# Attention sums turned in 32x32 blocks by VectorE instead of by TensorE, projection operands loaded already turned, and the last stage's loads and last sum rearranged

## The chip, the cores and the metric

The kernel runs on one core of a Trainium2 chip. The metric is the time of one execution in microseconds (us), taken as the median of several runs. The core has five engines that work in parallel and wait for each other by semaphores: TensorE (PE: matmuls, and transposes written as matmuls with an identity), VectorE (DVE), ScalarE (ACT), GpSimd (POOL) and SyncE (SP, which here only issues DMA transfers). A weight load of TensorE has its own row in the profile, PEld.

## What is computed

A transformer layer in float32. Attention over x of shape (2, 2048, 256) with 16 heads of 16 dimensions, a relative bias and a causal mask, then a residual and a layer norm; then a mixture of 48 experts in which each expert picks 128 of the 4096 tokens, and again a residual and a layer norm.

```python
q = (x @ WQ.T + bQ).reshape(b, t, N_HEADS, D_K).transpose(0, 2, 1, 3)     # k and v likewise
scores = jnp.einsum('bhqd,bhkd->bhqk', q, k) / jnp.sqrt(jnp.float32(D_K))
scores = scores + rel_bias.transpose(2, 0, 1)[None]
scores = jnp.where(causal[None, None], scores, -jnp.inf)
attn = jax.nn.softmax(scores, axis=-1)
out = jnp.einsum('bhqk,bhkd->bhqd', attn, v)
out = out.transpose(0, 2, 1, 3).reshape(b, t, d)
x = _layernorm(x + out @ WO.T + bO)
...
vals, idx = jax.lax.top_k(logits.T, cap)
out = jnp.zeros_like(xf).at[idx.reshape(-1)].add(y.reshape(-1, D))
x = _layernorm(x + out)
```

## The kernel before

The program is written out engine by engine; the order on each engine is the order of the Python loops, and every wait is by hand. There is no scheduler.

**Attention** (about 130 to 1100 us) runs over 8 groups of 4 heads (`group_pe`, `group_dve`). A group has 40 steps t, in four query blocks of 512 queries: block 0 has steps 0 to 3, block 1 steps 4 to 11, block 2 steps 12 to 23, block 3 steps 24 to 39. In a step TensorE makes four score tiles (L1492), adds a bias near the diagonal (L1506), and multiplies the exponentials of the step before by the values (L1545), summing into PSUM bank 6. ScalarE takes the exponentials (L795). In between TensorE also makes four tiles for the row maxima that will be needed 20 steps later (L1534), and VectorE reduces them (L993 with a bias, L997 without). These tiles go through a ring of three PSUM banks (`RING`), so TensorE's fourth maximum of a step waits until VectorE is done with the first (`ring_bank`). The last group makes no maxima after its step 19.

When a query block is complete, bank 6 holds its sums: on partition 32h + e the element e of head h (element 16 is the softmax's divisor), along the free axis the 512 queries. There are 32 such units. VectorE copies the bank to `o_sb` in the first step of the next block (`take_output`, L1014). In the step behind that TensorE turns `o_sb` by four 128x128 transposes (`turn_output`, L1557) into a bank of the ring, and VectorE divides it by the sums (`normalise`, L1021 and L1025) into `att`, which SP stores to `attended` with one DMA (`store_att`, L466). I name the four places of a group by the two steps concerned: **A** is steps 0 and 1 (block 3 of the group before), **B** steps 4 and 5, **C** steps 12 and 13, **D** steps 24 and 25. In B and D TensorE and VectorE also turn the row maxima there (L1551, L1010).

**Projection** works on 8 pairs of tiles, each in two halves u. SP loads the attended rows to `at_in` and the rows of x to `xr` (`load_tokens`, L556); TensorE turns `at_in` (`turn_attended`, L1564), the result is copied to `atT` (VectorE L1047 or ScalarE L812), TensorE multiplies by WO (`project_half`, L1572), VectorE adds x and bO (L1033) and takes means and variances. The first four pairs are done inside the last group's steps 28 to 36, one half per step (`early_pe`, `early_dve`); the others after the attention, from 1101 to 1142 us, where `norm1` on VectorE takes the sums, the statistics and the scaled rows (L1127) of one pair after the other, and TensorE turns these rows for the router (L1695, L1706). Then come the top-k search (DVE, to 1223 us) and the 48 experts (to 1495 us).

**The last stage.** The experts' outputs are added by indirect DMAs of POOL into two arrays in HBM, `summed_even` and `summed_odd`, in turn (L728). SP waits until both are complete, loads them in 8 chunks to `fin` and `fin_odd` (L619); POOL adds the two (L751), VectorE takes statistics (`fin_stats`, `fin_scales`), ScalarE normalises and SP stores.

Of the kernel before, what the change touches and what calls it, by code (L numbers as in the profile page):

```python
# [60 lines left out]
CHUNKS = TILES // FT  # L61
SETS = (0, 32, E)
# [66 lines left out]
def ring_places(g, shift):  # L129


    order = []
    for t in body_steps(g):
        if has_max(g, t):
            order += [(t, h) for h in range(HG)]
        if has_rows(g, t):
            order.append(("rows", t))
        if g != -1 and has_out(g, t):
            order.append(("out", t))
    return {key: ((r + shift) % 3, order[r - 3] if r >= 3 else 3 - r) for r, key in enumerate(order)}  # L140


BEFORE = ring_places(-1, 0)
FIRST = ring_places(0, len(BEFORE))
STEADY = ring_places(1, 0)
LAST = ring_places(GROUPS - 1, 0)
assert (len(BEFORE) + len(FIRST)) % 3 == 0 and len(STEADY) % 3 == 0
RING = (4, 5, 7)


def places_of(g):
    if not isinstance(g, int):
        return STEADY
    return {-1: BEFORE, 0: FIRST, GROUPS - 1: LAST}.get(g, STEADY)


def moe_layer(nc, x, WQ, bQ, WK, bK, WV, bV, WO, bO, table, Wr, W1, b1, W2, b2, out):
    ctx = ExitStack()
    with ctx:
# [6 lines left out]
        def dram(name, shape, dt):  # L166
# [11 lines left out]
        att_dram = dram("attended", [B, T, D], F32)  # L178
# [33 lines left out]
            pv_done o_copied o_turned recip_done att_done att_stored0 att_stored1  # L212
            at_loaded0 at_loaded1 xr_loaded0 xr_loaded1 at_turned at_copied y_ready std_done x1_done
# [5 lines left out]
            fin_bn fin_aggr fin_var fin_rstd fin_shift fin_std fin_done fin_done_v fin_stored""".split()  # L219
# [46 lines left out]
        with ExitStack() as st:  # L266
# [13 lines left out]
            att = sa("att", [P, 2, 4, HG * DK], F32)  # L280
# [88 lines left out]
        def _(sp):  # L369
# [201 lines left out]
            sp.wait_ge(att_stored[0], 16 * 16)  # L571
# [7 lines left out]
            sp.wait_ge(att_stored[1], 16 * 16)  # L579
# [49 lines left out]
        def _(pool):  # L629
# [125 lines left out]
        def _(act):  # L755
# [53 lines left out]
            def turn_attended(i):  # L809
                for u in range(2):  # L810
                    act.wait_ge(s["at_turned"], 2 * i + u + 1)
                    nc.scalar.copy(atT[:, u], ps[:, u, :]).then_inc(s["at_copied"], 1)  # L812

# [1048 lines left out]
```

## Time and profile before

| | us |
|---|---|
| median of 3 runs | 1539.04 (1538.87 to 1542.22) |
| the profiled execution, its own time | 1536.52 |
| span from its first to its last instruction | 1534.6 |
| TensorE busy | 1359.3 (89%) |
| VectorE busy | 1107.8 (72%) |
| ScalarE busy | 740.5 (48%) |
| GpSimd busy | 244.3 (16%) |

Of the chain of work that ended last, TensorE has 75% of the span and VectorE 13%. The span and the execution's own time differ by 1.9 us of start and end. The profile gives each instruction's start and duration on its engine; successive instructions of one engine overlap a little, so what an instruction costs its engine is read from the start of one to the start of the next, here called its slot.

### The profile page before, as it was taken

Reading aid. Unit: us, or ns where it says so; the run is one execution under the profiler, and the core shown is the slowest. Engines: PE = TensorE matmul, PEld = TensorE weight load, DVE = VectorE, ACT = ScalarE, POOL = GpSimd, SP = SyncE. Lnnn points to the kernel's source line nnn. Section 1 sums busy time; section 2 is a strip of 40 time slices with the busy share of each in tenths; the row PEclk is TensorE's granted clock in tenths of the full one; section 3 lists DMA queues with packets and bytes.
Section 4 is the critical chain, followed back from the end, with each engine's and each line's share of the span. In section 5 each row is a group of like instructions: output and inputs, shape, how many; then the busy total and the mean of one; then the engine's idle time right before and its main releaser. Section 6 shows DMA issues by size and latency. Waiting matters only on the chain.

```text
span 1534.6 us, 31306 instructions
## 1 busy us (share of the span) xinstructions
PE 1359.3 (89%) x12256; PEld 663.9 (43%) x12256; DVE 1107.8 (72%) x3416; ACT 740.5 (48%) x1196; POOL 244.3 (16%) x296
## 2 busy tenths in 40 slices
PE   8899999999999999999999999999960199999990
PEld 5453333333333323333332333333550199999980
DVE  5588778777777777787777878772479878863335
ACT  3333555565555556555456456556530044434444
POOL 4233000000000000000000000001120134444435
PEclk9999999999999999999999999999985599999995
DMA  7886433023243112212212200003369268989868
GB/s 216 256 265 224 102 93 93 9 81 79 75 133 72 47 59 68 67 60 68 67 60 49 86 4 7 9 5 95 106 220 362 90 194 234 250 242 246 237 156 332
DMA packets 157042, 196.34 MB, mean 128 GB/s; under 512 B 29408, under 2 KB 117376, under 8 KB 155808
## 3 DMA queue, kind: packets, MB, share of 16 engines
q1 hardware_dynamic: 147680, 181.76, 38.5%
q0 software_dynamic: 9216, 12.59, 4.0%
q8 instruction: 97, 1.59, 0.4%
q14 instruction: 49, 0.40, 0.1%
HBM read 149.75 MB, written 48.75 MB: 129 GB/s over the span
## 4 chain that ended last, share of the span: by engine, by line
PE 75%; DVE 13%; ACT 5%; DMA 2%; issue 2%; SPq 1%; POOL 1%; ACTq 0%; DVEq 0%; POOLq 0%
PE banks L1545 16%; PE banks L1534 14%; PE banks L1492 14%; PE banks L1788 12%; PE banks L1506 5%; ACT probs L795 4%; DVE dump L993 3%; PE banks L1803 3%; PE banks L1466 2%; DVE mpart L997 2%; PE banks L1572 2%; DVE top_i L1169 1%; DVE top_v L1167 1%; DMA q_split<-parts 1%; DVE logits L1171 1%
## 5 line engine op out<-in xcount | busy, mean ns | idle before, releaser
L795 ACT ACTIVATE probs<-banks 128x1024 f32<-128x1024 f32 (+3 forms) x640 | 538.3, 893 | 427.1 <-PE banks L1506 328.9
L993 DVE CUSTOM_DVE_ANT_0 dump<-banks,bq 128x512 f32<-128x512 f32 (+3 forms) x896 | 520.6, 631 | 142.5 <-PE banks L1534 140.5
L1534 PE MATMUL banks<-K,Q 96*128 96x512 bf16 (+3 forms) x1280 | 435.6, 350 | 16.6 <-DVE mpart L993 6.6
L1492 PE MATMUL banks<-Q,K 99*128 99x512 bf16 (+3 forms) x1280 | 401.0, 349 | 12.7 <-ACT probs L795 9.8
L1545 PE MATMUL banks<-probs,Vs 128*32 128x512 f32 (+3 forms) x2560 | 300.0, 541 | 0.2 <-ACT probs L795 0.2
L1534 PEld LDWEIGHTS banks<-K,Q 96*128 96x128 bf16 x1280 | 123.7, 97 | 318.3 <-DVE mpart L993 150.9
L997 DVE TENSOR_REDUCE mpart<-banks 128x1 f32<-128x512 f32 (+3 forms) x384 | 189.2, 550 | 53.4 <-PE banks L1534 52.9
L1788 PE MATMUL banks<-xgT,w 128*128 128x128 f32 x1536 | 195.2, 286 | 1.2 <-DVE xgT L1330 1.2
L1492 PEld LDWEIGHTS banks<-Q,K 99*128 99x128 bf16 x1280 | 122.8, 98 | 166.0 <-ACT probs L795 92.9
L1788 PEld LDWEIGHTS banks<-xgT,w 128*128 128x128 f32 x1536 | 186.1, 197 | 9.4 <-issue 9.4
L865 ACT ACTIVATE hid<-banks,b_c 128x128 f32<-128x128 f32 x384 | 109.8, 369 | 150.8 <-PE banks L1788 150.8
L652 POOL CAST m_parts<-negm 128x16 bf16<-128x16 f32 x32 | 6.3, 198 | 864.4 <-DVE negm L1003 864.4
L1506 PE MATMUL banks<-bk,flip 64*32 64x512 f16 (+3 forms) x3584 | 104.2, 301 | 0.0
L1545 PEld LDWEIGHTS banks<-probs,Vs 128*32 128x32 f32 x2560 | 50.3, 108 | 92.3 <-issue 86.2
L1330 DVE COPY xgT<-banks 128x256 f32<-128x256 f32 x48 | 20.3, 422 | 87.0 <-PE banks L1776 87.0
L993 DVE DVE_READ_ACCUMULATOR2_ANT mpart<- 128x1 f32 x896 | 74.5, 83 | 0.0
L1466 PE MATMUL banks<-xT,WT 128*128 128x512 f32 x128 | 61.5, 611 | 2.5 <-DVE rest L956 2.5
L1506 PEld LDWEIGHTS banks<-bk,flip 64*32 64x32 f16 x3584 | 31.0, 88 | 67.2 <-issue 64.4
L1736 PE MATMUL banks<-ident,top_v 128*128 128x128 f32 x2 | 0.7, 372 | 63.1 <-DVE rev L1184 63.1
L765 ACT ACTIVATE parts<-banks,bqk_s 128x512 bf16<-128x512 f32 x32 | 22.0, 688 | 67.3 <-PE banks L1466 38.6
L1803 PE MATMUL banks<-hid,w 128*64 128x128 f32 x768 | 52.5, 279 | 0.0
L715 POOL DMA_INDIRECT xg<-normed,idx_c x48 | 47.7, 994 | 22.8 <-issue 12.1
(171 smaller groups left out, 1080.5 us busy)
## 6 DMA issues: line engine op xcount, KB each, us to landing
w<-L_ffn_W SPq DMA_DIRECT2D x48, 1024.0 KB, 5.9
bq<-bias_wide SPq DMA_DIRECT2D x8, 2048.0 KB, 8.4
w<-L_ffn_W SPq DMA_DIRECT2D x48, 256.0 KB, 9.6
v_groups<-v_st SPq DMA_DIRECT2D x8, 1024.0 KB, 8.2
Vs<-v_groups SPq DMA_DIRECT2D x8, 1024.0 KB, 5.8
q_split<-parts SPq DMA_DIRECT2D x48, 128.0 KB
k_split<-parts SPq DMA_DIRECT2D x48, 128.0 KB
Q<-q_split SPq DMA_DIRECT2D x32, 192.0 KB, 3.0
```

Of the source, the lines that this page charges most:

```text
L715: nc.gpsimd.indirect_dma_start(out=xg[:, j % NBUF], out_offset=None, in_=x1_dram, in_offset=bass.IndirectOffsetOnAxis(ap=idx_c[:, j % NIDX ...
L795: nc.scalar.activation(probs[:, kt % 2, half, :, q0:QB], ps[:, 2 * half:2 * half + 2, q0:QB], ACT.Exp).then_inc(s["exp_done"], 1)
L865: nc.scalar.activation(hid[:, n % 2, j, :], ps[:, 2 + 2 * (n % 2) + j // 4, (j % 4) * P:(j % 4 + 1) * P], ACT.Gelu, bias=b1_c[:, n, j:j + ...
L993: V.tensor_tensor_reduce(out=dump[:, place, 0:width], in0=bank[:, 0:width], in1=bq_of[p][:, h, col:col + width][:, ::-1], scale=1.0, scala ...
L997: V.reduce_max(dst, bank[:, 0:width], AX.X).then_inc(s["max_done"], 1)
L1466: last = mm(ps[:, 2 + j % 2, :], lhsT=WT[:, j // 2, it, (j % 2) * P:(j % 2 + 1) * P], rhs=xT[:, n % 2, it, :], start=it == 0, stop=it == D ...
L1492: last = mm(ps[:, h, q0:QB], lhsT=Ks[p][0:ROWS + MROWS, h, kt * P:(kt + 1) * P], rhs=Qs[p][0:ROWS + MROWS, h, qb * QB + q0:(qb + 1) * QB], ...
L1506: last = mm(ps[k0:k0 + 32, h, q0:q0 + band], lhsT=flip[64 * (h % 2):64 * (h % 2) + 64, :], rhs=bk_of[p][64 * (h % 2):64 * (h % 2) + 64, h ...
L1534: mm(ring_bank(g, (t, h))[:, 0:(hi - lo) * P], lhsT=Qs[p][0:ROWS, h, i * P:(i + 1) * P], rhs=Ks[p][0:ROWS, h, lo * P:hi * P], start=True, ...
L1545: last = mm(ps[32 * h:32 * h + 32, 6, q0:QB], lhsT=Vs_of[p][:, kt, h, :], rhs=probs[:, kt % 2, h // 2, h % 2, q0:QB], start=kt == 0, stop= ...
L1788: last = mm(ps[:, 2 + 2 * (n % 2) + m // 4, (m % 4) * P:(m % 4 + 1) * P], lhsT=w1_of[w][:, sl, it, :].rearrange("p (c j) -> p c j", j=2)[: ...
L1803: last = mm(ps[64 * side:64 * side + 64, 1, h * P:(h + 1) * P], lhsT=w2_of[w][:, sl, j * KO:(j + 1) * KO], rhs=hid[:, n % 2, 2 * sl + j, : ...
```

## The change

`take_output` no longer copies bank 6 but turns it in 32x32 blocks on VectorE into `o_sb`: partition 32h + (query mod 32), and for each of the 16 blocks of queries 32 elements of the head. `normalise` takes the reciprocal and the product in place there and turns it back by a second block transpose into `att`, whose rows are now dimensions and whose columns are queries. `attended` in HBM is laid out by dimension ([B, D, T]), so `store_att` needs four DMAs, one per head, and `load_tokens` reads `atT` directly, in two DMAs per half; `atT` has a second buffer. `turn_output`, `turn_attended`, `at_in`, the copies to `atT` and the ring's places for outputs are gone; `ring_places` lists all groups in one order. In the last stage the first two even chunks are loaded as soon as the even array is complete, and of the last chunk POOL adds one half and VectorE the other.

```diff
             def store_att(g, hg, p, qb):
                 sp.wait_ge(s["att_done"], NQB * g + qb + 1)
-                sp.dma_start(
-                    att_dram[p, qb * QB:(qb + 1) * QB, bass.ds(hg * HG * DK, HG * DK)].rearrange(
-                        "(i p) n -> p i n", p=P), att[:, qb % 2]).then_inc(att_stored[qb % 2], 16)
+                for h in range(HG):
+                    row = (hg * HG + h) * DK
+                    sp.dma_start(att_dram[p, row:row + DK, qb * QB:(qb + 1) * QB], att[32 * h:32 * h + DK, qb % 2]
+                                 ).then_inc(att_stored[qb % 2], 16)
...
-                for dst, src, sm in ((at_in, att_dram, at_loaded[u]), (xr, x, xr_loaded[u])):
-                    sp.dma_start(dst[:, u], src[u].rearrange("(v r) n -> r v n", v=2)[i * P:(i + 1) * P]
-                                 ).then_inc(sm, 16)
+                for it in range(DT):
+                    sp.dma_start(atT[:, i % 2, u, it].rearrange("p (v c) -> p v c", v=2),
+                                 att_dram[u, it * P:(it + 1) * P].rearrange("p (v c) -> p v c", v=2)[
+                                     :, :, i * P:(i + 1) * P]).then_inc(at_loaded[u], 16)
+                sp.dma_start(xr[:, u], x[u].rearrange("(v r) n -> r v n", v=2)[i * P:(i + 1) * P]
+                             ).then_inc(xr_loaded[u], 16)
...
             def next_tokens(i):
                 for u in range(2):
-                    sp.wait_ge(s["at_turned"], 2 * (i - 1) + u + 1)
+                    wait(sp, s["y_ready"], 2 * (i - 2) + u + 1)
                     sp.wait_ge(s["xb_done"], 2 * (i - 1) + u + 1)
                     load_tokens(i, u)
...
-            for side in range(2):
-                sp.wait_ge(scattered[side], 16 * (E // 2))
-            for c in range(CHUNKS):
-                for side, dst in enumerate((fin, fin_odd)):
-                    sp.dma_start(dst[:, c], sum_rows(acc_of[side], c)).then_inc(acc_loaded[c], 16)
+            sp.wait_ge(scattered[0], 16 * (E // 2))
+            for c in range(EVEN_FIRST):
+                load_sum(0, c)
+            sp.wait_ge(scattered[1], 16 * (E // 2))
+            for c in range(EVEN_FIRST):
+                load_sum(1, c)
+            for c in range(EVEN_FIRST, CHUNKS):
+                for side in range(2):
+                    load_sum(side, c)
...
-                nc.gpsimd.tensor_tensor(fin[:, c], fin[:, c], fin_odd[:, c], ALU.add).then_inc(s["fin_added"], 1)
+                part = slice(0, FT if c < CHUNKS - 1 else FT // 2)
+                nc.gpsimd.tensor_tensor(fin[:, c, part], fin[:, c, part], fin_odd[:, c, part], ALU.add
+                                        ).then_inc(s["fin_added"], 1)
...
-                V.tensor_copy(o_sb[:, :], ps[:, 6, :]).then_inc(s["o_copied"], 1)
+                V.transpose(o_sb[:, :], ps[:, 6, :]).then_inc(s["o_copied"], 1)
-
-            def normalise(g, qb, bank):
+
+            def normalise(g, qb):
                 unit = NQB * g + qb
-                dve.wait_ge(s["o_turned"], unit + 1)
-                o4 = bank.rearrange("p (n e) -> p n e", e=32)
+                o4 = o_sb[:, :].rearrange("p (n e) -> p n e", e=32)
+                dve.wait_ge(s["o_copied"], unit + 1)
                 V.reciprocal(recip[:, :].rearrange("p (n e) -> p n e", e=1), o4[:, :, DK:DK + 1]
                              ).then_inc(s["recip_done"], 1)
-                wait(dve, att_stored[qb % 2], 16 * (2 * g + qb // 2))
                 dve.wait_ge(s["recip_done"], unit + 1)
-                V.tensor_tensor(att[:, qb % 2].rearrange("p i (h d) -> p (i h) d", h=HG), o4[:, :, 0:DK],
+                V.tensor_tensor(o4[:, :, 0:DK], o4[:, :, 0:DK],
                                 recip[:, :].rearrange("p (n e) -> p n e", e=1).to_broadcast([P, 16, DK]),
-                                ALU.mult).then_inc(s["att_done"], 1)
+                                ALU.mult).then_inc(s["o_scaled"], 1)
+                wait(dve, att_stored[qb % 2], 64 * (2 * g + qb // 2))
+                dve.wait_ge(s["o_scaled"], unit + 1)
+                V.transpose(att[:, qb % 2], o_sb[:, :]).then_inc(s["att_done"], 1)
...
             def fin_stats(c):
+                if c == CHUNKS - 1:
+                    dve.wait_ge(acc_loaded[c], 32)
+                    half = slice(FT // 2, FT)
+                    V.tensor_tensor(fin[:, c, half], fin[:, c, half], fin_odd[:, c, half], ALU.add
+                                    ).then_inc(s["fin_added_v"], 1)
+                    dve.wait_ge(s["fin_added_v"], 1)
                 dve.wait_ge(s["fin_added"], c + 1)
```

VectorE's order at place C of the first group, before: the copy of bank 6, the four maxima of the next step, then the two instructions of `normalise`.

```order
L997 TENSOR_REDUCE mpart<-banks 128x1 x16
L1014 COPY o_sb<-banks 128x512
L997 TENSOR_REDUCE mpart<-banks 128x1 x4
L1021 RECIPROCAL recip<-banks 128x16
L1025 TENSOR_TENSOR att<-banks,recip 128x256
L997 TENSOR_REDUCE mpart<-banks 128x1 x8
```

The same place on VectorE in the changed kernel; line numbers differ since lines are gone above.

```order
L988 TENSOR_REDUCE mpart<-banks 128x1 x16
L1006 STREAM_TRANSPOSE o_sb<-banks 128x512
L988 TENSOR_REDUCE mpart<-banks 128x1 x4
L1013 RECIPROCAL recip<-o_sb 128x16
L1016 TENSOR_TENSOR o_sb<-o_sb,recip 128x16x16
L1021 STREAM_TRANSPOSE att<-o_sb 128x512
L988 TENSOR_REDUCE mpart<-banks 128x1 x8
```

The copy has become a block transpose, and a second one stands between the product and the next maxima.

TensorE's order in the first steps of the early projection (last group, from step 28), before: `at_in` is turned, and the projection (WOT, atT) follows a step later.

```order
L1564 MATMUL banks<-ident,at_in 128x128 x4
L1492 MATMUL banks<-Q,K 128x512 x4
L1545 MATMUL banks<-probs,Vs 32x512 x4
L1564 MATMUL banks<-ident,at_in 128x128 x4
L1572 MATMUL banks<-WOT,atT 128x256 x4
L1492 MATMUL banks<-Q,K 128x512 x4
L1545 MATMUL banks<-probs,Vs 32x512 x4
L1564 MATMUL banks<-ident,at_in 128x128 x4
L1572 MATMUL banks<-WOT,atT 128x256 x4
```

The same steps on TensorE in the changed kernel.

```order
L1549 MATMUL banks<-WOT,atT 128x256 x4
L1487 MATMUL banks<-Q,K 128x512 x4
L1536 MATMUL banks<-probs,Vs 32x512 x4
L1549 MATMUL banks<-WOT,atT 128x256 x4
L1487 MATMUL banks<-Q,K 128x512 x4
L1536 MATMUL banks<-probs,Vs 32x512 x4
L1549 MATMUL banks<-WOT,atT 128x256 x4
```

The transposes are gone, and each projection stands one step earlier.

TensorE's order after the attention, pairs 4 to 6, before (x is turned for the router by the rows with `ident,x`).

```order
L1564 MATMUL banks<-ident,at_in 128x128 x8
L1572 MATMUL banks<-WOT,atT 128x256 x8
L1564 MATMUL banks<-ident,at_in 128x128 x8
L1572 MATMUL banks<-WOT,atT 128x256 x8
L1695 MATMUL banks<-ident,x 128x128 x8
L1564 MATMUL banks<-ident,at_in 128x128 x8
L1706 MATMUL banks<-x1T,WrT 32x128 x16
L1572 MATMUL banks<-WOT,atT 128x256 x8
```

The same piece in the changed kernel.

```order
L1549 MATMUL banks<-WOT,atT 128x256 x16
L1658 MATMUL banks<-ident,x 128x128 x8
L1549 MATMUL banks<-WOT,atT 128x256 x8
L1669 MATMUL banks<-x1T,WrT 32x128 x16
```

The projections of pairs 4 and 5 now follow each other at once, and nothing turns `at_in`.

## Rows read from the trace of the kernel before

**Rows 1.** Busy time by engine, one steady stretch: stretch, length, PE, PEld, DVE, ACT, POOL, clock

```profile
610.00:730.00 120.00, 116.97 (x1112) 38.53 (x1111) 94.96 (x293) 67.54 (x81) 3.33 (x16) 1.00 0.23 62
```

**Rows 2.** Groups by line and shape: count | busy us, mean ns | idle before, releasers

```profile
L1557 PE MATMUL banks<-ident,o_sb 128*128 128x128 f32 x128 | 20.5, 283 | 6.7 <-DVE mpart L993 4.1 <-DVE mpart L997 1.6 <-DVE o_sb L1014 0.9
...
L1025 DVE TENSOR_TENSOR att<-banks,recip 128x256 f32<-128x256 f32 x32 | 13.6, 425 | 3.9 <-DVE recip L1021 0.9
```

**Rows 3.** Timeline at a place C: start, duration, engine, line [idle before <- releaser]

```profile
532.24 0.68 DVE L1014 COPY o_sb<-banks 128x512 f32<-128x512 f32 x1
532.84 2.47 DVE L997 TENSOR_REDUCE mpart<-banks 128x1 f32<-128x512 f32 x4
...
534.17 0.66 PE L1557 MATMUL banks<-ident,o_sb 128*128 128x128 f32 x4 [0.20 <-DVE mpart L997]
534.75 1.06 PE L1545 MATMUL banks<-probs,Vs 128*32 128x512 f32 x8
...
535.58 0.42 DVE L1025 TENSOR_TENSOR att<-banks,recip 128x256 f32<-128x256 f32 x1
535.75 0.39 PE L1534 MATMUL banks<-K,Q 96*128 96x512 bf16 x1
...
536.18 2.48 DVE L997 TENSOR_REDUCE mpart<-banks 128x1 f32<-128x512 f32 x4 [0.18 <-PE banks L1534]
...
537.29 0.38 PE L1534 MATMUL banks<-K,Q 96*128 96x512 bf16 x1
```

**Rows 4.** Timeline at a place B

```profile
510.15 0.66 PE L1557 MATMUL banks<-ident,o_sb 128*128 128x128 f32 x4 [0.19 <-DVE mpart L993]
...
511.21 0.42 DVE L1025 TENSOR_TENSOR att<-banks,recip 128x256 f32<-128x256 f32 x1
512.08 0.39 PE L1534 MATMUL banks<-K,Q 96*128 96x512 bf16 x1
```

**Rows 5.** Timeline at a place D

```profile
451.25 0.66 PE L1557 MATMUL banks<-ident,o_sb 128*128 128x128 f32 x4 [0.38 <-DVE mpart L993]
...
452.66 0.42 DVE L1025 TENSOR_TENSOR att<-banks,recip 128x256 f32<-128x256 f32 x1 [0.46 <-DVE recip L1021]
452.83 0.39 PE L1534 MATMUL banks<-K,Q 96*128 96x512 bf16 x1
```

**Rows 6.** Timeline of one step of the early projection

```profile
1066.78 0.66 PE L1564 MATMUL banks<-ident,at_in 128*128 128x128 f32 x4
1067.28 1.89 PE L1572 MATMUL banks<-WOT,atT 128*128 128x256 f32 x8
```

**Rows 7.** Timeline after the attention: first projection, and scaled rows of pairs 4, 5, 7

```profile
1111.58 1.09 PE L1564 MATMUL banks<-ident,at_in 128*128 128x128 f32 x8
...
1113.00 3.69 PE L1572 MATMUL banks<-WOT,atT 128*128 128x256 f32 x16 [0.33 <-ACT atT L812]
...
1119.97 1.38 DVE L1127 TENSOR_SCALAR x<-res,mv,rstd 128x256 f32<-128x256 f32 x4
...
1125.37 1.38 DVE L1127 TENSOR_SCALAR x<-res,mv,rstd 128x256 f32<-128x256 f32 x4
...
1137.84 1.38 DVE L1127 TENSOR_SCALAR x<-res,mv,rstd 128x256 f32<-128x256 f32 x4
```

**Rows 8.** Timeline of the last stage: last scatter, loads, POOL's adds, VectorE behind them

```profile
1495.44 1.56 POOL L728 DMA_INDIRECT summed_odd<-y_sb,idx_s  x1 [0.76 <-DVE y_sb L1350]
1499.28 0.34 SPq L619 DMA_DIRECT2D fin<-summed_even  x1
...
1504.33 2.33 POOL L751 TENSOR_TENSOR fin<-fin,fin_odd 128x1024 f32<-128x1024 f32 x1 [7.33 <-DMA fin_odd<-summed_odd]
...
1523.09 2.35 POOL L751 TENSOR_TENSOR fin<-fin,fin_odd 128x1024 f32<-128x1024 f32 x1 [0.94 <-DMA fin_odd<-summed_odd]
...
1524.08 1.38 DVE L1392 TENSOR_SCALAR fvar<-fmv 128x4 f32<-128x4 f32 x1
...
1525.65 1.40 DVE L1387 BATCH_NORM_STATS2 fstats<-fin 128x6 f32<-128x256 f32 x4
```

More of the change, by code:

```diff
@@ L126, in body_steps, with ring_places @@
     return range(GROUP_STEPS - AHEAD if isinstance(g, int) and g < 0 else 0, GROUP_STEPS)
-def ring_places(g, shift):
+def ring_places():
     order = []
[L133 to L147, printed above, removed]
+    for g in range(-1, GROUPS):
+        for t in body_steps(g):
+            if has_max(g, t):
+                order += [(g, t, h) for h in range(HG)]
+            if has_rows(g, t):
+                order.append((g, "rows", t))
+    return {key: (r % 3, order[r - 3] if r >= 3 else None) for r, key in enumerate(order)}
+PLACES = ring_places()
 RING = (4, 5, 7)
[L151 to L154, printed above, removed]
 def moe_layer(nc, x, WQ, bQ, WK, bK, WV, bV, WO, bO, table, Wr, W1, b1, W2, b2, out):
@@ L806, in _ @@
             group(7)
[L809 to L812, printed above, removed]
             def turn_x1(i):
@@ L835, in _ @@
             keep_logits(EARLY - 1)
-            turn_attended(EARLY)
-            turn_attended(EARLY + 1)
             root(EARLY)
-            for i in range(EARLY + 1, PAIRS - 1):
-                turn_x1(i - 1)
-                turn_attended(i + 1)
-                root(i)
-                keep_logits(i - 1)
-            turn_x1(PAIRS - 2)
-            root(PAIRS - 1)
-            keep_logits(PAIRS - 2)
+            for i in range(EARLY, PAIRS - 1):
+                turn_x1(i)
+                root(i + 1)
+                keep_logits(i)
             turn_x1(PAIRS - 1)
@@ L983, in maxima @@
                     a = 4 * (GROUP_STEPS * g + t + AHEAD) + h
-                    bank = ring_bank(g, (t, h))
-                    place = places_of(g)[(t, h)][0]
+                    bank = ring_bank(g, t, h)
+                    place = PLACES[(g, t, h)][0]
                     if c <= 1:
@@ L1509, in add_bias, with ring_bank @@
                     last.then_inc(s["s_ready"], 1)
-            def ring_bank(g, key):
-                place, before = places_of(g)[key]
-                if isinstance(before, int):
-                    wait(pe, s["max_done"], 4 * (GROUP_STEPS * g + AHEAD) - before + 1)
-                elif before[0] == "rows":
-                    dq, q = ROWS_AT[before[1]]
-                    pe.wait_ge(s["m_copied"], NQB * (g + dq) + q + 1)
-                elif before[0] == "out":
-                    dq, q = OUT_AT[before[1]]
-                    pe.wait_ge(s["att_done"], NQB * (g + dq) + q + 1)
-                else:
-                    b_t, b_h = before
-                    pe.wait_ge(s["max_done"], 4 * (GROUP_STEPS * g + b_t + AHEAD) + b_h + 1)
+            def ring_bank(g, t, h):
+                place, former = PLACES[(g, t, h)]
+                if former is None:
+                    pass
+                elif former[1] == "rows":
+                    dq, q = ROWS_AT[former[2]]
+                    pe.wait_ge(s["m_copied"], NQB * (former[0] + dq) + q + 1)
+                else:
+                    pe.wait_ge(s["max_done"], 4 * (GROUP_STEPS * former[0] + former[1] + AHEAD) + former[2] + 1)
                 return ps[:, RING[place], :]
@@ L1611, in group_pe @@
                         dq, q = ROWS_AT[t]
-                        turn_max(g + dq, q, ring_bank(g, ("rows", t)))
-                    if with_scores and has_out(g, t):
-                        dq, q = OUT_AT[t]
-                        turn_output(g + dq, q, ring_bank(g, ("out", t)))
+                        turn_max(g + dq, q, ring_bank(g, "rows", t))
                     if with_scores:
@@ L1636, in lead_pe @@
                         dq, q = ROWS_AT[t]
[L1637 removed]
+                        turn_max(dq - 1, q, ring_bank(-1, "rows", t))
             pe.wait_ge(s["loaded_wq"], 16)
@@ L1675, in _ @@
             values(7, 1, 3, 15)
-            pe.wait_ge(s["res_done"], 2 * EARLY)
-            turn_output(7, 3, ps[:, RING[len(LAST) % 3], :])
-            def attended(i):
-                for u in range(2):
-                    turn_attended(i, u, ps[:, u, :])
             def project_out(i):
@@ L1717, in _ @@
             route(EARLY - 1)
-            attended(EARLY)
             project_out(EARLY)
-            attended(EARLY + 1)
-            for i in range(EARLY + 1, PAIRS - 1):
-                project_out(i)
-                turn_x1(i - 1)
-                attended(i + 1)
-                route(i - 1)
-            project_out(PAIRS - 1)
-            turn_x1(PAIRS - 2)
+            for i in range(EARLY, PAIRS - 1):
+                project_out(i + 1)
+                if i > EARLY:
+                    route(i - 1)
+                turn_x1(i)
             route(PAIRS - 2)
```

78 lines of the change are left out of this document (28 added, 50 removed).

## Prediction

> **What bounds the kernel now.** I read busy time by stretch first, then the groups by line, then the timeline at the places the diff touches. In a steady stretch of the attention TensorE is busy for 116.97 of 120 us and VectorE for 94.96, at a granted clock of 1.00 [rows 1]: on average TensorE is the bound. An average is not enough, though, because the change takes work from TensorE and gives work to VectorE in the same two steps, and there they are close. The groups show it: the 128 transposes of `o_sb` are 20.5 us busy, and TensorE sat idle 6.7 us before them, mostly for VectorE's maxima [rows 2]. So each place is worked out alone: when can TensorE go on, and when can VectorE?
>
> **Price of a block turn.** No row shows one. The nearest is the copy it replaces, 128x512 from PSUM: 0.60 us from its start to the next instruction's [rows 3]. Copy (512 elements, 0.68) and product (256 elements, 0.425 [rows 2]) differ by 1.0 ns per element, so both run one element after the other. I take 0.63 for a turn: the copy plus 32 elements for filling the first block, an estimate. The bounds are 0.43 (the product's whole duration, if a turn from SBUF went faster) and 1.20 (twice the copy, if every 4-byte element passed twice). The second turn also waits for the product, as the product waits for the reciprocal; the product's idle time is 3.9 us in 32 [rows 2], so 0.1 each.
> The Trainium skill, Vector Engine (DVE) Microarchitecture Reference, section 3.8, says that the block turn is pipelined to one element per cycle per lane; the copy's slope agrees for a copy, and no run here shows it for a turn. By that page the sum stays as it is.
>
> **Attention, place by place.** On VectorE a unit gains a turn, its wait and 0.03 for the first turn: 0.76. On TensorE it loses a slot of 0.58 (534.17 to 534.75 [rows 3]) and the wait in front. The cover for VectorE's 0.76 is the ring: TensorE's fourth maximum of the next step comes 1.54 behind the first (535.75 to 537.29 [rows 3]) and needs VectorE done with the first, 0.61 after it began (four take 2.47 [rows 3]). What stands queued behind that wait is the rest of TensorE's step: values and all later scores.
> - *C.* The product ends at 536.00 [rows 3]; with 0.76 the next maximum starts at 536.76 and ends at 537.37. TensorE, rid of 0.58 and of the 0.20 wait, starts the step at 534.97 and wants its fourth maximum at 536.51. It waits 0.86 and has won 0.78: a loss of 0.08.
> - *B.* The product ends at 511.63, TensorE's next step starts at 512.08 [rows 4], so VectorE has room. TensorE starts at 512.08 - 0.58 - 0.19 = 511.31 and wants its fourth at 512.85 or somewhat later (this step also has a bias); VectorE is done with the first at 511.63 + 0.76 + 0.61 = 513.00. The gain is 0.62 to 0.77; I take 0.7.
> - *D.* The product came 0.46 after the reciprocal [rows 5]; that wait is rare (3.9 us in all 32), so I set it to 0.1 and let the product end at 452.72. First maximum done at 454.09; TensorE, rid of 0.58 and 0.38, starts at 451.87 and wants its fourth at 453.41: it waits 0.68 of 0.96 won. Gain 0.28, or a loss of 0.08 if the 0.46 stays; I take 0.25.
> - *A.* The maxima there are narrower and VectorE has more room than at C, less than at B. Between 0 and 0.58; I take 0.2.
>
> A occurs 7 times, B and C 8 times, D 7 times and once in the last group, where no maxima are left and the whole slot of about 0.5 is won: 1.4 + 5.6 - 0.6 + 1.8 + 0.5 = 8.7 us. Each 0.1 us on both turns takes 0.2 from every place, 6 us in all. The three further issues of each store (0.34 each [rows 8]) stand on SP ahead of loads that are needed many steps later: nothing.
>
> **Early projection.** `turn_attended` holds TensorE 0.50 of each step (1066.78 to 1067.28 [rows 6]); 8 times, 4.0 us, and TensorE is the bound there (VectorE has no maxima left). Against it: the first projection now needs its operand where the transpose stood, and the unit's last store has four issues, three times 0.34 later, while VectorE's result, which no longer goes through TensorE, comes 0.5 or so earlier. I take 0.3 of wait, between 0 and 1.5: 3.7 us. The last unit's path (copy, TensorE, reciprocal, product) becomes turn, reciprocal, product, turn: 0 within 0.3.
>
> **Pairs after the attention.** The first projection starts at 1113.00, the transposes in front of it at 1111.58 [rows 7]: 1.42 us earlier, if operands are there, which SP loads while TensorE turns x. Then VectorE's chain sets the pace: scaled rows of pairs 4 and 5 are 5.40 apart, but from pair 4 to pair 7 it is 17.87, a mean of 5.96 [rows 7]. TensorE without transposes needs no more than 5.4, so the three intervals should come to some 16.4: 1.5 more. Sum 2.9 us; between 1.0 (if the two DMAs per half or the x loads become the pace) and 3.3.
>
> **Last stage.** SP waited until 1499.28 for the last odd scatter; the first sum began at 1504.33 [rows 8], 5.05 behind. Two even chunks now go ahead, so the first odd chunk shares the DMA engines with less: between 0.4 (its issue is no longer second) and 2; I take 0.9. POOL's sums follow each other in 2.55 (1504.33 to 1523.09 less the 0.94 wait, over 7 [rows 8]), so the last starts near 1521.3 without a wait, and its half is over 1.2 us later. VectorE has about 2.3 us of statistics of chunk 6 (1.40 for the first four [rows 8]) from 1521.3 on, then its half sum of 0.6: the last statistics start near 1524.2 instead of 1525.65. Gain 1.4 us, between 0.3 (last load no earlier) and 2.
> Row and rule on sharing: VectorE's small instruction at 1524.08 took 1.38 and ended at 1525.46, with POOL's sum (1525.44) [rows 8]; so the two can shut each other out. The Trainium skill, SBUF — State Buffer, "Who interferes with whom", says that a VectorE instruction with two SBUF inputs and a GpSimd instruction that reads SBUF exclude each other for their whole length; that would hit just this shared sum, and no row here shows it for a sum.
>
> **Sum.** 8.7 + 3.7 + 2.9 + 1.4 = 16.7 us. The profiled execution took 1536.5, its span 1534.6 and 1.9 around it; it would become 1519.8. The median of the runs lies 2.5 above it, so I predict 1539.0 - 16.7 = **1522.3**.
>
> **Rivals.**
> 1. *TensorE gets all of it back.* The ring covers VectorE's extra 0.76 everywhere; then 31 units give 0.58 + 0.2, 24 us, and the sum is 32: 1507. For it: 117 of 120 busy [rows 1]. Against: at C and D VectorE is already late before the change [rows 3, 5].
> 2. *Slower: VectorE becomes the bound of the attention.* A turn of 1.20 instead of 0.63 adds 0.57 twice, 1.14 at all 31 places, about 33 us after B's room of 0.15 is used; 16.7 becomes -17: 1556. It decides from a turn of about 0.92, where 60 turns times 0.29 eat the 17 us. For it: no row of a turn, and VectorE has no slack at C. Against: the copy's slope [rows 2, 3].
> 3. *No change.* A turn of 0.87 to 0.97, or one near 0.8 with pairs and last stage at their low bounds: 1534 to 1544.
> 4. *The shared sum excludes itself.* If the last load still lands at 1523.09 [rows 8], POOL's half runs to 1524.3 and VectorE's 0.6 comes behind it: 0.7 instead of 1.4, so 1523.0. It is what the SBUF page's rule gives if the two halves meet; with loads earlier they don't.
>
> **How the numbers follow.** Forecast 0.70, with its own range 1513 to 1530 (turn of 0.5 to 0.75, and the bounds of the other terms); rival 1 0.08; rival 2 0.08; rival 3 0.09; rival 4 0.05, inside the forecast's range. A difference of 0.3%, 4.6 us, is about what a measurement of this kernel can tell. Faster than 1534.4: 0.70 + 0.08 + 0.05, and a little of rival 3, 0.84; same 0.08; slower 0.08. The range for 8 in 10 is the forecast's, drawn out by 3 us toward rival 1 and 2 toward rival 3: 1510 to 1532. Rivals 1 and 2 and most of 3 stay outside, some 0.2.
>
> **What would show it.** Turn rows of 128x512 near 0.63 from start to start; if near 1.2, rival 2. At C and D TensorE's idle time in front of its fourth maximum (L1534 before) grows, by 0.7 to 0.9 each; if it doesn't, rival 1. B is shorter by 0.7. Steps of the early projection are 3.7 instead of 4.2, the first without a wait over 1 us. The scaled rows of pairs 4 to 7 are 5.4 to 5.5 apart. The last stage's first sum comes under 4.6 us after the odd wait, and VectorE's half sum takes 0.6 to 0.7, not 1.2 or more. I am wrong if the turn costs more than 0.9, or if the new DMA shapes (16 rows of 2 KB out, 512 bytes in) hold up the projection by several us.

## The result and the profile after

| | before | after |
|---|---|---|
| median of the runs, us | 1540.86 (1538.87 to 1544.33) | 1532.59 (1531.66 to 1534.47) |
| ratio after to before | | 0.9945, 95% interval 0.9933 to 0.9957 |
| span of the profiled execution | 1534.6 | 1530.8 |
| TensorE busy | 1359.3 | 1340.7 |
| VectorE busy | 1107.8 | 1126.3 |

The change made the kernel 8.3 us faster; 16.7 were forecast, from a base of 1539.0 that measured 1540.86 with more runs, and the time lies just above the range. Cut at marks that both traces have, the time went as follows. The second value in each pair is from a second profile: of the changed kernel itself (run e11 below), and of a kernel that is the kernel before up to the last stage (e3).

| stretch, us | before | after | forecast gain | gain |
|---|---|---|---|---|
| start to the last group's third output | 1046.70, 1047.64 | 1038.65, 1037.90 | 8.7 | 8.1 to 9.7 |
| from there to the last output (early projection) | 51.25, 51.26 | 48.19, 48.19 | 3.7 | 3.1 |
| first scaled row to the top-k search (pairs) | 41.61, 42.06 | 43.48, 43.98 | 2.9 | -1.4 to -2.4 |
| last scatter's issue to the end (last stage) | 39.16 | 44.02, 44.51 | 1.4 | -4.9 to -5.4 |

The attention did what was forecast. Two later stages, which were to gain 4.3, lost 6 to 8. From the search to the last scatter both need the same (353.4 before; 354.0 and 353.5 after). By the spans of the profiled executions the kernel gained 3.8 to 4.1 us (1534.6 against 1530.8 and 1530.5), by the medians 8.3: the profiled executions of the kernel before and of e3 lay 3 to 4 us under their medians, those of the changed kernel at theirs or 2 under. What the timed runs of the kernel before have more is in no trace.

**Attention.** The groups by line and shape of the changed kernel (count | busy us, mean ns | idle before, releasers) answer to [rows 2]; the first line answers to [rows 1].

```profile
610.00:730.00 120.00, 115.27 (x1117) 36.81 (x1116) 97.45 (x299) 67.46 (x81) 3.31 (x16) 1.00 0.22 62
```

```profile
L1021 DVE STREAM_TRANSPOSE att<-o_sb 128x512 f32<-128x512 f32 x32 | 22.8, 711 | 3.2
L1006 DVE STREAM_TRANSPOSE o_sb<-banks 128x512 f32<-128x512 f32 x32 | 22.7, 709 | 13.3 <-PE banks L1536 13.3
...
L1016 DVE TENSOR_TENSOR o_sb<-o_sb,recip 128x256 f32<-128x256 f32 x32 | 13.6, 425 | 1.1
```

A turn lasts 0.71 us from PSUM and from SBUF alike, against 0.68 for the copy [rows 3]. The timeline of the changed kernel at the place C that answers to [rows 3]:

```profile
528.89 0.71 DVE L1006 STREAM_TRANSPOSE o_sb<-banks 128x512 f32<-128x512 f32 x1
...
529.52 2.45 DVE L988 TENSOR_REDUCE mpart<-banks 128x1 f32<-128x512 f32 x4
...
532.64 0.38 PE L1525 MATMUL banks<-K,Q 96*128 96x512 bf16 x1
532.69 0.71 DVE L1021 STREAM_TRANSPOSE att<-o_sb 128x512 f32<-128x512 f32 x1
533.32 3.15 DVE L988 TENSOR_REDUCE mpart<-banks 128x1 f32<-128x512 f32 x5
534.03 0.39 PE L1525 MATMUL banks<-K,Q 96*128 96x512 bf16 x1 [0.79 <-DVE mpart L988]
```

From start to start a turn takes 0.63. TensorE's slot for the transposes is gone, and its fourth maximum waits 0.79 instead (0.72 to 0.79 at C in all eight groups, 0.52 at D in seven).

**Pairs after the attention.** The timeline of the changed kernel; the scaled rows (L1116) of pairs 4 to 7 answer to [rows 7].

```profile
1107.49 2.47 DVE L1116 TENSOR_SCALAR x<-res,mv,rstd 128x256 f32<-128x256 f32 x4
1107.58 1.27 POOL L689 TENSOR_TENSOR xb<-xr,bO_b 128x512 f32<-128x512 f32 x1 [0.60 <-DMA xr<-L_attn_x]
...
1113.72 2.33 DVE L1116 TENSOR_SCALAR x<-res,mv,rstd 128x256 f32<-128x256 f32 x4
1114.19 1.38 POOL L689 TENSOR_TENSOR xb<-xr,bO_b 128x512 f32<-128x512 f32 x1 [1.46 <-DMA xr<-L_attn_x]
...
1119.15 0.43 DVE L1128 TENSOR_SCALAR var<-mv 128x4 f32<-128x4 f32 x1
...
1120.07 3.22 DVE L1116 TENSOR_SCALAR x<-res,mv,rstd 128x256 f32<-128x256 f32 x4
1120.54 1.40 POOL L689 TENSOR_TENSOR xb<-xr,bO_b 128x512 f32<-128x512 f32 x1 [0.98 <-DMA xr<-L_attn_x]
...
1126.38 0.17 DVE L1128 TENSOR_SCALAR var<-mv 128x4 f32<-128x4 f32 x1
...
1127.04 1.38 DVE L1116 TENSOR_SCALAR x<-res,mv,rstd 128x256 f32<-128x256 f32 x4
```

Four scaled rows took 1.38 in every pair before [rows 7]; now they take 2.33 to 3.22 wherever POOL's sum `xb` runs beside them, and 1.38 for pair 7, where none does. From pair 4 to pair 7 it is 19.55 us instead of 17.87.

A second loss lies behind pair 7: from its scaled rows to the search it is 5.73 us in both profiles of the changed kernel, 4.21 before. TensorE turns these rows there and makes the router's scores of them. Before:

```profile
1138.62 1.30 PE L1695 MATMUL banks<-ident,x 128*128 128x128 f32 x8 [1.39 <-DVE x L1127]
...
1140.60 1.08 PE L1706 MATMUL banks<-x1T,WrT 128*32 128x128 f32 x32 [0.68 <-ACT x1T L818]
```

In the changed kernel:

```profile
1127.83 1.97 PE L1658 MATMUL banks<-ident,x 128*128 128x128 f32 x8 [2.07 <-DVE x L1116]
...
1130.47 1.93 PE L1669 MATMUL banks<-x1T,WrT 128*32 128x128 f32 x32 [0.68 <-ACT x1T L815]
```

The granted clock was 1.00 here before (1138 to 1142.1). Now it is 1.00 up to 1127, 0.57 from 1127 to 1129 and then 0.50, the 1.2 GHz level; TensorE had been busy for 1.08 of the 3.00 us from 1124 to 1127. In all twelve traces with the new attention the clock falls before the search, and the stretch is 4.96 to 5.73 us long: 4.96 at a mean clock of 0.79, 5.73 at 0.52. In the kernel before and in e3 the clock stays at 1.00 up to the search and the stretch is 4.21. No run tried to keep the clock up. In all, the stage is 1.3 shorter up to pair 4 (18.20 for 19.53), 1.7 longer to pair 7 and 1.5 longer behind it: 1.9 lost.

**Last stage.** The timeline of the changed kernel, answering to [rows 8].

```profile
1486.78 1.56 POOL L728 DMA_INDIRECT summed_odd<-y_sb,idx_s  x1 [0.79 <-DVE y_sb L1339]
1488.09 0.82 SPq L609 DMA_DIRECT2D fin<-summed_even  x2
1492.28 0.80 SPq L609 DMA_DIRECT2D fin_odd<-summed_odd  x2
...
1497.62 17.36 POOL L752 TENSOR_TENSOR fin<-fin,fin_odd 128x1024 f32<-128x1024 f32 x8 [9.28 <-issue]
...
1499.98 1.41 DVE L1382 BATCH_NORM_STATS2 fstats<-fin 128x6 f32<-128x256 f32 x4 [13.57 <-POOL fin L752]
...
1504.49 0.17 DVE L1391 RECIPROCAL frstd<-fstd 128x4 f32<-128x4 f32 x1
...
1504.69 2.18 DVE L1393 SCALAR_TENSOR_TENSOR fshift<-fmv,frstd 128x4 f32<-128x4 f32 x1
...
1521.14 0.69 DVE L1377 TENSOR_TENSOR fin<-fin,fin_odd 128x512 f32<-128x512 f32 x1
...
1521.86 1.41 DVE L1382 BATCH_NORM_STATS2 fstats<-fin 128x6 f32<-128x256 f32 x4
```

In the kernel before, VectorE's two small instructions behind a sum stood so:

```profile
1511.11 0.82 DVE L1392 TENSOR_SCALAR fvar<-fmv 128x4 f32<-128x4 f32 x1
...
1512.05 0.16 DVE L1398 SCALAR_TENSOR_TENSOR fshift<-fmv,frstd 128x4 f32<-128x4 f32 x1
1512.13 2.35 POOL L751 TENSOR_TENSOR fin<-fin,fin_odd 128x1024 f32<-128x1024 f32 x1 [0.22 <-DMA fin_odd<-summed_odd]
```

The first ended with POOL's sum (1511.91), the second began before POOL's next one, which had waited 0.22 for its load.

In the changed kernel POOL's first sum starts 10.84 us behind the last scatter's issue instead of 8.89. Its eight sums then follow each other without a gap, done by 1515; but VectorE, with an instruction of four elements a partition that lasts 2.18 us, only begins the statistics of chunk 4 then, and those of the last chunk 7 us later.

### The profile page after: what moved, and what is told of

The parts are those of the page before. It is cut to its first block, busy times and chain, and to the rows that moved or that the text cites. A ratio compares the mean times of both kernels' runs of the same rounds, so it can differ in the third digit from the quotient of the medians.

```text
span 1530.8 us, 31009 instructions
## 1 busy us (share of the span) xinstructions
PE 1340.7 (88%) x12064; PEld 644.5 (42%) x12064; DVE 1126.3 (74%) x3441; ACT 736.4 (48%) x1188; POOL 242.6 (16%) x296
## 4 chain that ended last, share of the span: by engine, by line
PE 69%; DVE 17%; ACT 5%; DMA 3%; issue 2%; SPq 2%; POOL 1%; DVEq 0%; ACTq 0%; POOLq 0%
PE banks L1536 14%; PE banks L1525 14%; PE banks L1487 13%; PE banks L1745 12%; PE banks L1501 5%; ACT probs L797 5%; DVE mpart L988 3%; PE banks L1760 3%; DVE dump L984 3%; PE banks L1461 2%; DVE top_i L1158 1%; DVE top_v L1156 1%; DVE logits L1160 1%; DVE att L1021 1%; PE banks L1549 1%
```

## Experiments

Each ratio is to the kernel before on the same chip, with its 95% interval; the changed kernel's is 0.9945.

**The changed kernel again.** No edit.

> The changed kernel once more, as a second profile of it and for its ratio on the same chip as the other two: 0.9933 to 0.9957, distances of the scaled rows of 19 to 20 us from pair 4 to 7, and about 44 us from the last scatter's issue to the end. If either of the last two is off by over 1 us, what was read from its first trace is a single execution's.

0.9951 (0.9937 to 0.9965); pairs 4 to 7 in 19.33 us, 44.51 us from the last scatter to the end. What was read above is no accident of one execution.

**The second turn made twice.**

```diff
+                V.transpose(spare[:, :], o_sb[:, :])
                 V.transpose(att[:, qb % 2], o_sb[:, :]).then_inc(s["att_done"], 1)
```

> The changed kernel with the second block turn made twice, once into a spare buffer (0.62 us more on VectorE for each of the 32 units). The forecast's arithmetic: at C, D and A VectorE's extra time shifts TensorE's wait by its full 0.62, at B by 0.5 (its room of 0.15 is used up already): 30 places times 0.6, some 18 us, 1550. Rival (the ring covers VectorE's extra time everywhere): under 3 us, 1533 to 1535.

1551.88 us, ratio 1.0076 (1.0062 to 1.0090): 0.0131 more than the changed kernel, 20 us, or 0.65 for each of 31 places. The timeline at the same place C:

```profile
540.00 0.71 DVE L1022 STREAM_TRANSPOSE spare<-o_sb 128x512 f32<-128x512 f32 x1
540.64 0.67 DVE L1023 STREAM_TRANSPOSE att<-o_sb 128x512 f32<-128x512 f32 x1
541.23 4.94 DVE L989 TENSOR_REDUCE mpart<-banks 128x1 f32<-128x512 f32 x8
541.94 0.39 PE L1527 MATMUL banks<-K,Q 96*128 96x512 bf16 x1 [1.38 <-DVE mpart L989]
```

The wait at TensorE's fourth maximum grew from 0.79 to 1.38, by nearly the turn's slot. There is no slack on VectorE at these places: the arithmetic by places holds, the rival of a covering ring does not.

**The old last stage in the changed kernel; the new one alone in the kernel before.** The edits put back, or put in, the last stage of the diff: the order of the loads, POOL's last sum and `fin_stats`.

> The changed kernel with the whole last stage as in the kernel before (both waits first, loads in the old order, POOL adds all of the last chunk). Theory: the new last stage loses some 5 us (44.0 us from the last scatter's issue to the end of the span, 39.2 in the kernel before); so this comes to about 1528, 39 to 40 us behind the last scatter. Rival: the one profiled execution of the kernel before was quick there (it lay 4 us under its median), and the last stage costs the same; then 1531.5 to 1533. By the forecast, 1.4 us slower: 1534.

> The kernel before with the new last stage and nothing else of the change. Theory (new last stage loses 5 us): 1540.9 + 5 = 1546, 44 us from the last scatter to the end. Rival (last stage costs the same): 1540 to 1542. By the forecast (gain of 1.4): 1539.5.

The old stage in the changed kernel: 1529.86 us, 0.9924 (0.9910 to 0.9937), 39.6 us from the last scatter (1484.84) to the end (1524.4). The new stage alone: 1546.35 us, 1.0032 (1.0020 to 1.0044), slower by 4.9 us, and 44.2 us long (1496.70 to 1540.9). The loss is the new stage's own, in either kernel. The rest of the change alone gains 0.0076 of 1542, 11.7 us.

**Means and variances of the last stage in PSUM.**

```diff
+            def means(c):
+                if c == CHUNKS - 1:
+                    return fmv[:, c]
+                return ps[:, 0, 2 * FT * c:2 * FT * (c + 1)].rearrange("p (v k) -> p v k", k=2)
...
-                V.tensor_scalar(fvar[:, c], fmv[:, c, :, 1], EPS, None, ALU.add).then_inc(s["fin_var"], 1)
+                V.tensor_scalar(fvar[:, c], means(c)[:, :, 1], EPS, None, ALU.add).then_inc(s["fin_var"], 1)
...
-                V.scalar_tensor_tensor(fshift[:, c], fmv[:, c, :, 0], -1.0, frstd[:, c], ALU.mult, ALU.mult
+                V.scalar_tensor_tensor(fshift[:, c], means(c)[:, :, 0], -1.0, frstd[:, c], ALU.mult, ALU.mult
```

> The changed kernel; in the last stage VectorE keeps the means and variances of chunks 0 to 6 in PSUM instead of SBUF, so that its two small instructions behind them (128x4, TENSOR_SCALAR and SCALAR_TENSOR_TENSOR) read one operand from PSUM. Theory: POOL's sums, which now follow each other without a gap, shut out VectorE's instructions that use both of its SBUF ports; the SCALAR_TENSOR_TENSOR of 2.18 us falls to under 0.3 us, VectorE keeps up with POOL's sums, and the end comes 3 to 6 us earlier: 1527 to 1530. If the loads then compete with stores that start earlier, POOL's sums are 2.5 instead of 2.17 us apart and the gain is 2 to 3 us. Rival: VectorE is late for another cause (the loads); then the time stays within 0.7 us of 1532.6.

1527.87 us, 0.9905 (0.9890 to 0.9921). The timeline of this kernel's last stage:

```profile
1487.09 1.56 POOL L728 DMA_INDIRECT summed_odd<-y_sb,idx_s  x1 [0.75 <-DVE y_sb L1339]
1498.08 17.39 POOL L752 TENSOR_TENSOR fin<-fin,fin_odd 128x1024 f32<-128x1024 f32 x8 [9.43 <-issue]
...
1504.47 0.16 DVE L1392 TENSOR_SCALAR fvar<-banks 128x4 f32<-128x4 f32 x1
...
1504.75 0.16 DVE L1398 SCALAR_TENSOR_TENSOR fshift<-banks,frstd 128x4 f32<-128x4 f32 x1
...
1517.08 1.40 DVE L1387 BATCH_NORM_STATS2 fstats<-fin 128x6 f32<-128x256 f32 x4
```

POOL's sums are the same (17.39 us without a gap), and the instruction of 2.18 us takes 0.16. VectorE now keeps up with POOL, and the stage is 38.9 us long instead of 44.0. So VectorE was shut out while POOL's sums held something that both need, and that an instruction with an operand in PSUM does without. The Trainium skill, SBUF — State Buffer, "Who interferes with whom", names it: a port pair that GpSimd shares with VectorE, which VectorE takes for an instruction with two SBUF inputs, or for copies and tensor-scalar instructions in their two-port modes, whole instruction against whole instruction. The trace agrees: SCALAR_TENSOR_TENSOR and TENSOR_SCALAR are held up, the statistics (1.39 to 1.41) and RECIPROCAL (0.17) never.

**The same with the loads in the old order**, behind both waits; the last sum stays shared.

> The kernel with means in PSUM (0.9905 of the kernel before), but with the loads of the last stage in the old order behind both waits; POOL and VectorE still share the last sum. It prices the early even loads by themselves. Theory from the traces: in the three kernels with early even loads POOL's first sum starts 10.8 to 11.0 us behind the last scatter's issue, in the two with the old order 8.9 to 9.0, so the old order starts the sums 2 us earlier, but POOL's sums are then 2.55 apart instead of 2.17 since stores compete with loads: the end comes 0 to 2 us earlier, ratio 0.989 to 0.9905. Rival (the forecast's term): the early even loads bring the end forward by 0.4 to 2 us, and without them the ratio is 0.991 to 0.992.

1527.29 us, 0.9918 (0.9903 to 0.9933), 38.85 us from the last scatter to the end.

```profile
1486.25 1.56 POOL L721 DMA_INDIRECT summed_odd<-y_sb,idx_s  x1 [0.74 <-DVE y_sb L1332]
...
1495.21 2.33 POOL L745 TENSOR_TENSOR fin<-fin,fin_odd 128x1024 f32<-128x1024 f32 x1 [7.41 <-DMA fin_odd<-summed_odd]
...
1513.48 1.27 POOL L745 TENSOR_TENSOR fin<-fin,fin_odd 128x512 f32<-128x512 f32 x1 [0.18 <-DMA fin_odd<-summed_odd]
```

The sums start 8.96 us behind the scatter and come 2.6 apart, each waiting some 0.2 for its load (the second 0.5); with early even loads they start at 10.99 and come 2.30 apart (17.39 less the last half sum's 1.25, over 7; the expectation's 2.17 took eight whole ones). The ratio fell where the rival had put it (0.991 to 0.992), but its interval overlaps that of the kernel with early loads (0.9905), so the ratios do not tell the two apart; by the traces (38.85 against 38.9) the early loads are worth nothing. Against the wholly old stage (39.16 in the kernel before, 39.6 put back into the changed one) shared sum and means in PSUM are worth 0.3 to 0.7 together.

**Pairs: atT issued ahead; two buffers for xr.** The first moves both halves' loads of `atT` ahead of SP's wait for `xb`. The second gives `xr` a second buffer, and SP waits so:

```diff
-                    sp.wait_ge(s["xb_done"], 2 * (i - 1) + u + 1)
+                    wait(sp, s["xb_done"], 2 * (i - 2) + u + 1)
```

> The changed kernel, but SP issues both halves' loads of atT ahead of its wait for xb, and only the load of xr behind it (four semaphores for atT instead of two, for its two buffers). Theory: in the stage after the attention SP's issue of two atT transfers (1.17 us per half) ahead of xr (0.60) lengthens the loop xb done, loads issued, xr landed, xb, and so sets the distance of the scaled rows; pairs 4 to 7 then take 17 to 18 us instead of 19.55, and the time falls by 1.5 to 3 us, to about 1530. Rival: the block of VectorE's scaled rows (2.3 to 3.2 us instead of 1.38) by POOL's xb sums sets the distance; then pairs 4 to 7 stay at 19 to 20 us and the time within 0.7 us of 1532.6.

> The changed kernel with two buffers for xr, so that SP waits for the xb of two pairs back instead of one, and issues the loads in the same order as in the changed kernel. Theory: what sets the distance of the scaled rows of pairs 4 to 7 (19.55 us in the changed kernel, 18.17 with atT issued early) is the loop of one buffer (xb done, issue, landing, xb); without it VectorE's own chain sets the pace as the forecast had it, 16.4 to 17 us, and the time is 2.5 to 3.5 us under the changed kernel's: its ratio to the kernel before about 0.9925. Rival 1: SP's issuing (six transfers of 0.6 us and two stores of 0.5 us per pair, 4.6 us) or the block of VectorE by POOL's xb sets it: 18 us or more, gain under 1.5 us.

1531.91 us, 0.9932 (0.9919 to 0.9946), and 1530.92 us, 0.9935 (0.9920 to 0.9950); pairs 4 to 7 in 18.17 and 17.97 us. Neither reached what its theory said (17 to 18, and 16.4 to 17); both are 1.5 to 2 us under the changed kernel by their ratios, with intervals that overlap its own. What the distances are made of shows at the end of the second one, behind the last `xb`:

```profile
1118.84 1.23 DVE L1128 TENSOR_SCALAR var<-mv 128x4 f32<-128x4 f32 x1
...
1120.56 1.38 DVE L1116 TENSOR_SCALAR x<-res,mv,rstd 128x256 f32<-128x256 f32 x4
...
1125.69 1.38 DVE L1116 TENSOR_SCALAR x<-res,mv,rstd 128x256 f32<-128x256 f32 x4
```

With no sum of POOL beside it, a distance is 5.13. All others in the kernels with the new attention are 5.13 plus what TENSOR_SCALAR took above 1.38 (scaled rows) and 0.17 (var). In the changed kernel: 5.13 + 1.09 = 6.22 (read 6.23), 5.13 + 0.95 + 0.26 = 6.34 (6.35), 5.13 + 1.84 = 6.97 (6.97). So it is the block by POOL's `xb`, and the loads matter only by when they let `xb` run.

**Three buffers for xr, x loaded two pairs ahead of atT.** `load_x` waits for the `xb` of three pairs back.

> The changed kernel with three buffers for xr, and SP loads x two pairs ahead, apart from atT. In the traces so far each distance of scaled rows of pairs 4 to 7 is 5.13 us plus what VectorE's two TENSOR_SCALAR groups (scaled rows 1.38, var 0.17) took longer while POOL's xb ran: 5.13 + 1.09 and 5.13 + 1.84 in the changed kernel, 5.13 + 0.96 + 0.55 with two buffers. Theory: POOL's sums block VectorE there, and with x landed early each xb stands right behind the res that frees its buffer, beside the statistics, which are not blocked; then the distances are 5.1 to 5.4 (15.4 to 16.2 in all instead of 19.55), and the ratio is 0.991 to 0.992. Rival: the operands' loads (atT, 1.2 us of issue per half) set the distance; then 17.5 us or more, and 0.9935 as with two buffers.

1536.22 us, 0.9964 (0.9951 to 0.9978), where 0.991 to 0.992 was expected: as a whole 2 us slower by the median than the changed kernel on the same chip (e11, 1534.13), with intervals that overlap a little. In the stage in question the theory held; the timeline there:

```profile
1115.66 1.38 DVE L1121 TENSOR_SCALAR x<-res,mv,rstd 128x256 f32<-128x256 f32 x4
...
1116.96 1.28 DVE L1032 TENSOR_TENSOR res<-banks,xb 128x512 f32<-128x512 f32 x2
...
1117.72 2.50 POOL L694 TENSOR_TENSOR xb<-xr,bO_b 128x512 f32<-128x512 f32 x2 [3.27 <-DVE res L1032]
...
1120.79 1.38 DVE L1121 TENSOR_SCALAR x<-res,mv,rstd 128x256 f32<-128x256 f32 x4
...
1125.27 1.02 DVE L1133 TENSOR_SCALAR var<-mv 128x4 f32<-128x4 f32 x1
...
1131.90 1.38 DVE L1121 TENSOR_SCALAR x<-res,mv,rstd 128x256 f32<-128x256 f32 x4
```

`xb` stands right behind the `res` that frees its buffer, beside the statistics, and pairs 4 to 7 take 16.24 us: 5.13, 5.98, 5.13. What the middle one has more is `var` (1.02), beside a MEMSET of POOL that runs from 1125.30 to 1126.26. The loss is earlier: SP issued six x loads ahead of `atT`, and the first projection waited for `atT`.

```profile
1052.28 3.75 PE L1554 MATMUL banks<-WOT,atT 128*128 128x256 f32 x8 [4.15 <-DMA atT<-attended]
```

```profile
1050.00:1054.00 4.00, 1.72 (x4) 1.48 (x5) 0.00 (x0) 0.00 (x0) 0.00 (x0) 0.69 1.09 288
1054.00:1058.00 4.00, 4.00 (x13) 1.84 (x16) 1.70 (x5) 1.08 (x2) 1.16 (x1) 0.50 0.31 100
```

In its busy time by stretch (columns as in [rows 1]) the granted clock falls to 0.50, the 1.2 GHz level, while TensorE waits (0.78 from 1051 to 1052, 0.50 from 1052 on), and the projection took 3.75 us instead of the 1.99 it takes at 1.00. From the last group's third output to the last one it is 55.32 us instead of 48.19: 7.1 more for a wait of 4.15.

**Combinations.** Two buffers and means in PSUM; three buffers and means in PSUM; then the same with the x loads put behind those of `atT`.

> The changed kernel with two buffers for xr and with the means of the last stage in PSUM. If the two causes are separate stages of the program, the gains add up: the ratio of the two-buffer kernel plus that of the PSUM kernel less that of the changed kernel (0.9945), about 0.9885, 1525. If they are not separate, it stays at that of the better one.

> Both remedies: three buffers for xr and x loaded ahead, and the last stage's means in PSUM. Different stages, so their gains should add up: with 4 us from the means and 3.5 to 5 us from the x loads against the changed kernel (0.9945), 0.988 to 0.989, 1522 to 1525; if they don't, 0.9905 as the means alone.

> Three buffers for xr and the means in PSUM as in the kernel before it, but with the x loads put behind the atT loads: the first two pairs' atT and x in the order of the changed kernel, x of the later pairs behind atT. In the kernel before it six x loads ahead of atT held up the first projection (4.15 us of wait, start at 1052.28 instead of 1046.74 to 1047.5) and the granted clock fell to 0.50 behind that wait. Theory: with that gone, the attention ends as in the changed kernel (first scaled rows near 1089), the distances from pair 4 to 7 stay at 15.4 to 16.3 us, and the last stage at 38.9 us: the changed kernel less 3 to 4 and less 5, 1523 to 1526, ratio 0.987 to 0.9895. Rival: the x loads still delay the first projections; then 0.991 or more.

1525.04 us, 0.9904 (0.9890 to 0.9918); 1531.58 us, 0.9939 (0.9925 to 0.9953); 1525.04 us, 0.9901 (0.9884 to 0.9918). The middle one keeps the late first projection and is 6.5 us slower than the last one, 5.4 by the spans; from the last group's third output to the last it has 53.66 us, the last one 48.31. The last one has pairs 4 to 7 in 16.23 us, the first scaled row to the search in 40.36, and 38.9 us from the last scatter (1483.59) to the end (1522.5). In the traces the second remedy shows in its own stage: 41.21 and 40.36 us from the first scaled row to the search, 43.17 with the means alone, and spans of 1523.0 and 1522.5 against 1526.0. In the ratios it does not show (0.9905, 0.9904, 0.9901, each with up to 0.0017 to either side). So all three ratios missed what was expected of them, 0.9885, 0.988 to 0.989 and 0.987 to 0.9895, and how much the second remedy adds to the whole time stays open. The first and the last beat both the kernel before and the changed one.

## Why the prediction was half right

- **Price of a turn, 0.63:** right. 0.63 to 0.64 from start to start, from PSUM and from SBUF, in 61 of 64 rows; the other three stand before a wait. The Trainium skill, Vector Engine (DVE) Microarchitecture Reference, section 3.8, has the turn at one element per cycle per lane. The trace agrees: 512 elements turned take 0.71, 512 copied 0.68 [rows 3]. Rivals 2 and 3 needed 0.8 or more; that the time came within 1.4 us of rival 3's is not by its cause.
- **Attention place by place, 8.7:** right, 8.1 to 9.7. TensorE's new wait is 0.79 at C, forecast 0.86, and 0.52 at D, forecast 0.68. The doubled turn confirms the mechanism; rival 1 is out.
- **Early projection, 3.7:** mechanism right, size 0.6 too large; 3.1. The first projection had no long wait for `atT`.
- **Pairs after the attention, 2.9:** wrong, also against its low bound of 1.0; it lost 1.4 to 2.4. The first projection did start earlier, 10.8 us behind the first scaled row instead of 12.6. The step that failed is "the three intervals should come to some 16.4": they came to 19.55. What it says of TensorE's transposes held: the three distances before have 1.4 us that 5.13 and the longer TENSOR_SCALARs leave over, and these are gone. But POOL's block of VectorE, for which the prediction has no term here, grew from 1.05 us in the three distances (`var` of 0.45 and 0.94 instead of 0.17) to 4.15. The bound named the loads as a possible pace; what late loads did was to push `xb` on POOL beside VectorE's scaled rows, which it held up. With `xb` out of their way the intervals are 16.24. That this is near 16.4 is luck: 0.85 of it is POOL's MEMSET beside `var`. The stretch behind pair 7, for which the sum has no term either, lost 1.5 more at the lower clock.
- **Last stage, 1.4:** wrong; it lost 4.9 to 5.4. "The last starts near 1521.3 without a wait" and the last statistics near 1524.2, that is 25.9 and 28.8 us behind the last scatter, took VectorE as following POOL. POOL's last sum did start 26.9 behind it, but the last statistics 35.1. VectorE had followed because each of POOL's sums waited 0.2 for its load, and its small instructions slipped into that gap; with the new order of the loads the gaps went. That the gap let them in is read from the rows, as no run changed it alone; that the block itself made the stage long is shown by the means in PSUM. The other step that failed is the first sum, forecast 0.9 earlier: it came 2 us later, and why is open.
- **Rival 4** looked for the exclusion in the one new instruction. That one, the half sum, took 0.69: POOL had been done for 6 us. The row that the prediction read, a VectorE instruction of 1.38 that ended with POOL's sum [rows 8], was the sign; it should have been asked of every VectorE instruction near a POOL sum in the stages that the change moved.

## What to carry to other kernels

Where VectorE and GpSimd work on SBUF side by side, list which VectorE instructions are longer than their like, and ask for each change of loads when the other engine's instructions will run: a wait of 0.2 us per sum may be what lets the other engine in. Look at the granted clock of every stretch that a change touches, too; here TensorE's last step before the search cost 1.5 us more at the lower one. Small operands that pass through PSUM take an instruction out of that contest. And where an engine's slot is moved to one without slack, price it by the wait at the next buffer, place by place; averages of busy time say nothing of it.

## What was not expected of the hardware

- Four elements a partition can cost nearly as much as a sum of 1024: SCALAR_TENSOR_TENSOR of 128x4 took 2.18 us beside POOL's sums, 0.16 with one operand in PSUM.
- POOL's sums of 128x1024 came 2.30 apart without gaps and lasted 2.33 to 2.35 with them: where POOL never waited for a load, VectorE bore the exclusion.
- Two loads of `atT` held SP 1.17 us per half, against mostly 0.36 to 0.41 for the one of `at_in`, for the same bytes (two of 128 KB, one of 256 KB).
- During a wait of 4.15 us of TensorE the granted clock fell to 0.50, and the next projection took 3.75 instead of 1.99 us.
- With the clock at 0.50 behind pair 7 TensorE's turns took 1.97 instead of 1.30 us and the router's matmuls 1.93 instead of 1.08.
- Left open: in all eleven traces with early even loads POOL's first sum starts 10.7 to 11.5 us behind the last scatter's issue, though SP's wait for the odd array ends anywhere between 4.0 and 5.5 us behind it, and though the loads of its chunk have landed 1.1 to 2.3 us before by their semaphore. In the three with the old order it starts 0.15 to 0.24 behind that landing. What holds that first sum was not tried.
